# Feed-forward of block-rounded values: block maxima in free columns of PSUM banks, with the first-layer products waiting for the shift

**Profile.** One profiled execution on the slowest core, in us unless ns is written; L12 is line 12 of the kernel. 1 busy time (PEld: TensorE's weight loads), 2 busy tenths in 40 slices (PEclk: granted clock), 3 DMA queues, 4 the chain that ended last, 5 costly groups with the idle time before them and its releaser, 6 DMA issues. The chain is left out here.

```text
span 2927.4 us, 61920 instructions
## 1 busy us (share of the span) xinstructions
PE 2326.2 (79%) x20767; PEld 1534.4 (52%) x20767; DVE 2051.6 (70%) x5010; ACT 1453.3 (50%) x2472; POOL 1671.0 (57%) x2078
## 2 busy tenths in 40 slices
PE   0016638878878787879999999986997999999997
PEld 0004414434434344646666666656994666666664
DVE  8988817778787878367655666645764777777775
ACT  3434424546555555434544545535774555545553
POOL 3546630333342423235777788873554887888886
PEclk9997757989998999789999999998998999999998
DMA  2030022232323231301111111123331222222222
GB/s 59 0 135 0 0 70 75 76 105 72 112 72 102 82 91 62 102 12 30 46 46 46 43 48 45 49 69 84 103 98 30 58 65 65 61 60 63 68 54 63
DMA packets 200232, 184.54 MB, mean 63 GB/s; under 512 B 36736, under 2 KB 163777, under 8 KB 200002
## 3 DMA queue, kind: packets, MB, share of 16 engines
q1 hardware_dynamic: 191824, 164.98, 19.3%
q0 software_dynamic: 8192, 16.79, 2.0%
HBM read 105.65 MB, written 69.60 MB: 60 GB/s over the span
## 5 line engine op out<-in xcount | busy, mean ns | idle before, releaser
L1868 DVE CUSTOM_DVE_ANT_0 a_scored<-a_pMax,a_causal 128x128 bf16<-128x128 f32 (+3 forms) x1024 | 449.9, 486 | 379.0 <-PE a_pMax L2086 340.8
L1082 DVE TENSOR_REDUCE a_max<-a_pair_banks 128x2 f32<-128x1024 f32 (+3 forms) x512 | 404.6, 820 | 177.9 <-PE a_pair_banks L649 165.7
L1777 ACT ACTIVATE a_PT<-a_pST 128x1024 f32<-128x1024 f32 (+1 forms) x384 | 339.1, 883 | 369.7 <-PE a_pST L2076 327.1
L1006 ACT ACTIVATE a_PT<-a_pair_banks 128x1024 f32<-128x1024 f32 (+1 forms) x384 | 334.4, 883 | 302.2 <-PE a_pair_banks L649 301.0
L1695 POOL TENSOR_SCALAR_AFFINE_SELECT a_PT<-a_PT 128x256 f32<-128x256 f32 x512 | 208.7, 419 | 253.3 <-ACT a_PT L1777 224.9
L2094 PE MATMUL a_pO<-a_PT,a_V 128*64 128x512 f32 (+3 forms) x2048 | 309.2, 445 | 6.5 <-POOL a_PT L1695 6.4
L1713 POOL TENSOR_TENSOR a_SM<-a_PT 128x768 f32<-128x768 f32 x128 | 234.7, 1833 | 10.7
L1303 PE MATMUL a_pair_banks<-a_QS,a_KS 64*128 64x512 bf16 (+3 forms) x1024 | 144.3, 322 | 99.9 <-DVE a_max L1082 56.7
L2094 PEld LDWEIGHTS a_pO<-a_PT,a_V 128*64 128x64 f32 x2048 | 137.0, 138 | 164.4 <-issue 123.0
L1717 POOL TENSOR_TENSOR a_SM<-a_SM,a_PT 128x512 f32<-128x512 f32 x128 | 214.3, 1674 | 10.6
L2069 PE MATMUL a_pST<-a_q_high,a_k_high 64*128 64x512 f32 (+3 forms) x1024 | 199.8, 387 | 24.1 <-ACT a_PT L1777 20.7
(11 more groups left out here) (337 smaller groups left out, 6435.5 us busy)
## 6 DMA issues: line engine op xcount, KB each, us to landing
a_rden<-inverse_sums_dram SPq DMA_DIRECT2D x128, 256.0 KB
a_KS<-k_parts_dram SPq DMA_DIRECT2D x64, 224.0 KB
a_QS<-q_parts_dram SPq DMA_DIRECT2D x64, 192.0 KB
m_x<-x_sorted_dram SPq DMA_DIRECT2D x71, 128.0 KB, 2.3
y_sorted_dram<-m_y SPq DMA_DIRECT2D x71, 128.0 KB, 1.8
x_sorted_dram<-ffn_zeros SPq DMA_DIRECT2D x17, 512.0 KB, 5.1
q_parts_dram<-a_parts SPq DMA_DIRECT2D x16, 384.0 KB
k_parts_dram<-a_parts SPq DMA_DIRECT2D x16, 384.0 KB
```

What stands on the lines that cost most here:

```text
L1006: a.activation(PT[p][:, :, at:at + w], score_bank[k][:, :, 0:w], ACT.Exp, scale=SCALE).then_inc(exped.sem, 1)
L1082: last = v.tensor_reduce(MX[:, :, p, j], max_bank[m][:, :, at:at + (j + 1) * P], AX.X, ALU.max, negate=True)
L1777: a.activation(PT[s.q % 2][:, :, k * TOK:k * TOK + w], pST[:, :, 0:w], ACT.Exp, scale=SCALE).then_inc(exped.sem, 1)
L1868: last = v.tensor_tensor_reduce(scored[:, cc, at:at + w], pMax[:, cc, at:at + w], causal[:, TOK - w:], -1.0, 3e38, ALU.add, ALU.min, MX[pa ...
```

**Timings so far.**

- median of 3 executions: 2887.59 us (2880.6 to 2891.63)
- span of the profiled execution: 2927.4 us
- span of the feed-forward: about 191 to 374 us
- VectorE, busy of each 40 us in 210 to 370 us: 33.3 to 33.8 us
- GpSimd, the same: 25.8 to 27.4 us
- TensorE, the same: 23.4 to 25.9 us
- ScalarE, the same: 18.3 to 19.8 us
- one turn, from one maximum of x to the next: 10.04 us (331.35 to 341.39), and 11.16 us (341.39 to 352.55)

**Task.**

```python
def block_quant(v, m_bits, bk):              # m_bits = 3, bk = 32
    vb = v.reshape(*lead, K // bk, bk)
    amax = jnp.max(jnp.abs(vb), axis=-1, keepdims=True)
    e = jnp.floor(jnp.log2(jnp.maximum(amax, tiny)))
    scale = jnp.exp2(e - m_bits)
    q = jnp.round(vb / scale) * scale
...
h = lowprec_linear(x, w_fc, b_fc, M_BITS_FC, BLOCK_K)      # 128 -> 512
h = jax.nn.gelu(h, approximate=False)
return lowprec_linear(h, w_proj, b_proj, M_BITS_PROJ, BLOCK_K)   # 512 -> 128
```

**Change tried.** The SBUF tile `am` goes. The block maxima of x and of the weights are written to the first 16 float columns of the bank `pT`, which also takes the turned x; those of the hidden values to the first 32 columns of `pF[0]` or `pF[2]`, banks of the first-layer products. There they are masked in place, and the magic number is read from there into SBUF. Two waits are new: VectorE's step on x waits until ScalarE has evicted the turned x of the turn before (`xT_in`), and the first-layer products of a half wait for the shift of the half before last (`h_shifted`).

```diff
-        am = sb("ffn_amax", [P, 32])
...
         pY = ps("ffn_pY", [P, TB, P])
+        amx, am = pT[:, 0:32].bitcast(F32), [pF[2 * s][:, 0:32] for s in range(2)]
...
             round_blocks(step, v, blocks(Wf[:].rearrange("p c k -> p (c k)")), blocks(wq[:, 0]),
-                         blocks(bigx[:]), am[:, 0:16], ccx[:])
-            round_blocks(step, v, blocks(Wp[:]), blocks(wq[:, 1]), blocks(bigx[:]), am[:, 0:16], ccx[:])
+                         blocks(bigx[:]), amx, ccx[:])
+            round_blocks(step, v, blocks(Wp[:]), blocks(wq[:, 1]), blocks(bigx[:]), amx, ccx[:])
...
             def round_x(step, b):
                 x_rounded.wait(v, b - 1)
+                xT_in.wait(v, b - 1)
                 xn = XN[:, bass.ds(b * TB, TB), :].rearrange("p t (n e) -> p (t n) e", e=32)
-                round_blocks(step, v, xn, None, blocks(bigx[:]), am[:, 0:16], ccx[:])
+                round_blocks(step, v, xn, None, blocks(bigx[:]), amx, ccx[:])
...
                     gelued.wait(v, i)
                     h_rounded.wait(v, i - 2)
-                    round_blocks(step, v, pair(H, s), None, blocks(big[s][:]), am[:], cc[s][:])
+                    round_blocks(step, v, pair(H, s), None, blocks(big[s][:]), am[s], cc[s][:])
...
                     xT_in.wait(pe, b)
                 gelued.wait(pe, i - 2)
+                h_shifted.wait(pe, i - 2)
```

**After the run.** About level: a run takes 0.35% less time than it did.

| | before | after |
|---|---|---|
| median of 10 executions | 2884.8 us (2876.31 to 2891.63) | 2873.78 us (2868.02 to 2880.18) |
| ratio after / before | | 0.9965, 95% interval 0.9951 to 0.9979 |
| end of VectorE's work in the feed-forward (start of the key mask) | 374.2 us | 360.9 us |
| span of the profiled execution | 2927.4 us | 2866.3 us |

The changed kernel is faster by 0.35%, about 10 us (0.0035 x 2884.8), between 6 and 14. The two spans differ by 61 us, which is not the change: the profiled execution of before is far above its own median, and what it has more lies behind the feed-forward. The first score step of the second attention starts at 1258.0 us there and at 1244.2 us after, 13.8 us apart, and only from there do the two draw apart to 61. So the feed-forward (called the stage from here on) is compared by its own stretch, which both traces have from 192 us on.

The account below looks back on a forecast made before the run. VectorE was taken as busiest in the feed-forward, its four dependent instructions per rounded operand setting a turn's length. Saving 0.25 us for each of 48 operands, 12 us all on the path, gave 2875 us, range 2861 to 2889.

Parts of the forecast that it names:

- Mask and magic number run through at about 180 ns each: Feed-forward rounding on VectorE: with maxima in PSUM, neither instruction waits for GpSimd; the middle mask had taken 522 ns.
- Not all of it comes back: Of 17 us of mask stretch plus some magic-number hold, part returns: the following shift reads two SBUF operands and is held.
- 0.25 us are saved for each of 48 operands, 12 us: Net saving over the feed-forward's rounded operands, after the shift's own hold: 12 us in sum.
- In the example: Mask begun at 342.11 us: shift ready near 342.5, still starting about 342.7, saving the magic number's 0.2 us and a gap.
- All that is saved is on the path: Feed-forward: the 12 us saved shorten the kernel in full, since nothing else runs beside this stage.
- The new waits cost little: First-layer products began at 338.12 us, after the shift they would now need had ended at 336.93 us.
- the way to the other side: PSUM maxima and masking cost some 150 ns more per operand, the shift's wait takes the rest: near 2890 us.
- adding up the stretch alone: Feed-forward masks and magic numbers, if the shift is not held: gain of 20 to 24 us, near 2866 us.

**Why the prediction was right.**

VectorE rounds in four dependent steps: block maxima, a mask, a magic number, and the shift, the addition of that number to the tile; GpSimd then takes the number off again (the un-shift). The change moves the 16 or 32 maxima and their mask from SBUF into PSUM, and the magic number is computed from there into SBUF. **The main cause of the gain: while an instruction of GpSimd ran, VectorE's mask and magic number on SBUF were held until it was nearly done, and on PSUM they are not.** They took 42.4 us in the kernel before and 18.9 us after, and the feed-forward (the stage) became 13.3 us shorter. With GpSimd's share of the work cut (half of its un-shifts of hidden values and all token sums left out), the masks on SBUF went from a median of 522 to 181 ns without any PSUM, and the change then brought nothing (2862.4 against 2862.1 us, the stage 1.0 us longer).

The prediction was 2875 us, 12 us of gain. The mechanism and the total were right; one step, how the gain is made up for each operand, was not, and that an even 0.25 us gave the right total was in part luck. The steps:

- *Mask and magic number run through at about 180 ns each.* They did, at 174 to 199 ns.
- *Not all of it comes back, since the shift, an addition of two SBUF operands, is held as well.* Shown: its mean went from 1225 to 1454 ns for the hidden values. With the magic number computed twice and the shift reading the copy in PSUM, all 32 shifts of hidden values took 1220 to 1222 ns and the stage was 7.0 us shorter than with the copy in SBUF.
- *0.25 us are saved for each of 48 operands, 12 us.* The stage became 13.3 us shorter, 0.28 us for each in the mean, and the whole kernel 10 us (6 to 14 by the interval). But no operand is like the mean. For the 16 of x, masks and magic numbers gave back 10.3 us and the shifts took 0.2, some 0.63 us each; for the 32 of hidden values 13.2 and 7.3 us, some 0.18 us each.
- *In the example, an operand of x, the shift is then held itself, and only the magic number's own 0.2 us and a gap are saved.* This step missed. The magic number of x had been held too, by GpSimd's next instruction (0.64 us at 342.72 us; 475 ns in the mean before, 174 after), and the shift of x is hardly held at all (706 ns against 692): it comes ready just before GpSimd lets go. From the start of the mask to that of the shift the example took 1.29 us before (342.11 to 343.40), and its counterpart after 0.43 us (341.52 to 341.95).
- *All that is saved is on the path.* Nearly. Of 23.5 us freed, the shifts took back 7.5; 2.4 us became idle time before the maxima and 0.4 us longer maxima.
- *The new waits cost little.* Added alone to the kernel before they cost nothing measurable (ratio 1.0003, 0.9987 to 1.0018). With the faster chain some wait does arise: VectorE is idle 5.9 us for gelu in place of 3.5, and 5.9 us for the eviction of the turned x. A part of it follows from GpSimd, whose un-shift of x went from 1046 to 1252 ns in the mean because the shift now holds it up. How the 2.4 us divide between that and the two waits was not tried.
- *Masking in PSUM could cost 150 ns more for each operand,* the way to the other side. No run shows such a price. It costs about 8 ns on the maxima, and 17 ns on a mask and 9 ns on a magic number of 32 columns (199 against 182, 191 against 182), some 34 ns in all.

That the gain had to stay far below the stretch that the masks showed was the step that mattered: adding up the stretch alone gave 20 to 24 us, and 23.5 us was indeed what masks and magic numbers lost.

On the mechanism, the Trainium skill's page "SBUF — State Buffer", section "Who interferes with whom", says that VectorE and GpSimd share one pair of SBUF ports under an exclusive lock, which VectorE needs in its two-port modes, and for its second input where both lie in SBUF. The traces agree, with 522 against 181 ns for the mask and 1454 against 1224 ns for the shift. The Trainium skill's page "VectorE: DVE Perf Modes", section "Why PSUM operands drop a tier", says that an operand in PSUM keeps an instruction out of the two-port mode. This agrees with masks and magic numbers that never stretch there.

The same hold stands right behind the stage. There VectorE has an instruction of 64 columns in SBUF while GpSimd clears a tile with two instructions of 3.5 us, in the kernel before and after:

```profile
386.09 3.52 DVE L1071 TENSOR_SCALAR a_parts<-key_mask 128x64 bf16<-128x64 f32 x1 [11.72 <-PEq L348]
...
372.80 6.96 DVE L1073 TENSOR_SCALAR a_parts<-key_mask 128x64 bf16<-128x64 f32 x1 [11.72 <-PEq L348]
```

In the profile after it lasted through both, in those of before and of the five experiments through one. So in that profile the next step began about 9.8 us earlier than before (390.6 to 380.8) instead of 13.3. By the first score step of the second attention nothing of that was left, 13.8 us (1258.0 to 1244.2). Whether it happens in every execution of the changed kernel can't be told from one trace.

**What to carry to other kernels.**

Look for a tiny VectorE instruction on SBUF that takes several times its shortest time, and ends just after one of GpSimd. Here such masks and magic numbers were held by GpSimd, and reading their small operand from PSUM freed them for some 10 to 20 ns each. Before counting the gain, look at the next instruction of the chain: here it read two SBUF operands and was held in its turn, so that of 23.5 us 7.5 came back. Go by single instructions and their ends, kind by kind, and not by one example for all.

Moving one operand of the shift to PSUM as well ended its hold, 6.6 us in 48 instructions, but it was not free here. The magic number was computed twice, since GpSimd went on reading a copy in SBUF, and the stage came out 3.0 us longer than with the change alone (363.9 against 360.9 us). Whether one copy in PSUM would do for both was not tried.

**What the hardware showed beyond that.**

The hold ends before GpSimd's instruction does by the profile. In the kernel after, a shift at 338.14 us took 1.83 us and so began its work at 338.14 + 1.83 - 1.22 = 338.75, 0.14 us ahead of GpSimd's recorded end at 338.89. A mask of x in the kernel before, which began at 342.11 us and ended at 342.69, gives the same: 342.69 - 0.17 = 342.52 us, against GpSimd's 342.66. The same subtraction gives 0.13 to 0.15 us for each of the 19 shifts of the kernel after that took over 30 ns more than their shortest. The shifts of x, but for one, came ready 0.14 us or less before GpSimd's end, or with GpSimd idle, and passed unheld; that is a matter of how long this chain takes. With one more instruction of 182 ns in front they came after that end, beside GpSimd's next instruction, and most were held (1082 ns in the median).

The second SBUF operand need not be large: the held shift reads 16 or 32 magic numbers, each repeated over 32 columns, and with just these read from PSUM no shift was held.
